# Redoing the written order of five queues in a fused attention and FFN kernel on eight cores

## The chip, the cores and the metric

The kernel runs on all 8 cores of one Trainium2 chip, each with its own four sequences and no exchange between them. The time is device microseconds of the slowest core, so whatever lengthens one core's chain lengthens the result.

## The reference

Per sequence, x and ctx are 64 x 512 float32. `xattn` is linear attention with 8 heads of 64; `ffn` is a layer norm and two products whose inputs and weights are rounded to int8 steps per row.

```
x = x + xattn(layernorm(x), ctx, ctx, Wq, Wk, Wv, Wo, bo, g)
x = x + ffn(layernorm(x), gamma, beta, w1, b1, w3, b3)

xattn: qh = softmax(Wq q, over the 64 rows of a head) / 8 ; kh = softmax(Wk k, over the 512 positions)
       context = kh vh^T ; out = Wo (context^T qh) + bo ; out / |out| * g * 8
ffn:   h = layernorm(x)*gamma + beta ; h = q8(h) q8(w1)^T + b1 ; h = gelu(h) ; q8(h) q8(w3)^T + b3
       q8(a) = round(a / s) * s with s = max|a| of the row / 127
```

## The kernel before

A core holds four sequences b = 0 to 3. Each goes through the same stages. The guards (line 1074) are eight products per sequence whose row maxima DVE takes (`maximum`, lines 750 and 752); the maxima are transposed to X (`k_row`, `q_rows`) and used inside the real logits (1112 to 1116). ACT takes exponentials (`exp`, 486); `kv` (1129) multiplies them with the transposed context into G; ACT copies G out (`kv_copy`, 492); `m_rows` (1141) folds Wv and Wo in; DVE normalises (`m_sums`, `m_normalise`) into Mblk. `attend` (1159, four blocks j) multiplies by the q exponentials, and DVE divides (`head_sums` 777, `divide` 784); POOL adds the heads (`halve`). Two sequences form a group g, whose 128 x 512 rows then go through the FFN: group 0 inside the attention of the last sequences, group 1 after the last `attend`.

The order on each engine is written out by hand as one list of calls per engine (POOL, ACT, DVE, PE), and SyncE issues its DMAs in a list of its own. An engine executes its list strictly in that order; semaphores make each call wait for its inputs, so a call that has to wait also holds all calls behind it. `POOL_STEPS` and `CONST_V` only number the calls so that others can wait for them. `keep_warm` (1266) puts 128 x 512 products of zeros between real work on PE ("fillers"); their results are not read.

The names that the steps below touch:

- At the start, `prep_c(0)` (ACT) makes the high half of ctx 0 and `c_lo0` (DVE, 718) the low half; `wk_hi` (ACT, 435) copies Wk; `guard(0, 0)` needs these. `wk_lo0` (DVE, 701) and `c_again` (ACT, 459: a second copy of ctx b, out of `c_rows`) are needed by the first logits only. `identity_copy("identb")` needs POOL's `ident1`. `rsqrt("p0", ...)` ends in `nmr`, with which ACT makes the q input of sequence 0 (`prep_q(0)`).
- The second FFN weight, w3 (1 MB), is loaded into `c_rows`, over the ctx rows, when they are no longer needed. SyncE therefore waits ahead of that DMA (line 255) for `c_lo0`, for all three `c_lo` on POOL, and for every `prep_c` and every `c_again` on ACT.
- `weight_max(1, 0)` (DVE, 809) is the first reader of w3, and waits for its landing:

```
            def weight_max(i, p):
                if p == 0:
                    dve.wait_ge(w_in[i], 16)
```

- `attend(1, 0)` waits for `divide(0, 3)` and for `m_normalise(1, 1)`, both on DVE.
- In the FFN, `ffn_bias` (1238) starts the accumulation with a diagonal product, `ffn_matmul` (1254) adds the four blocks; for group 1 each comes in two halves of 256 columns.

Of the kernel before, what the change touches and what calls it, by code (L numbers as in the profile page):

```python
# [18 lines left out]
F32 = mybir.dt.float32  # L19
# [9 lines left out]
P = 128  # L29
# [11 lines left out]
WARM_MATMULS = 11  # L41
# [12 lines left out]
    "warm", "magic", "neg_magic", "identb", "wk_lo0", "q_sel", "g8", "ident16",  # L54
# [24 lines left out]
def build(nc, x2, c2, ctxT, xg, wq2, wk2, wv, woT, bo, g2, rowsB, w1, w3, out):  # L79
# [14 lines left out]
    with ExitStack() as es:  # L94
# [172 lines left out]
        def _(pool):  # L267
# [94 lines left out]
            memset("ones_c0", cA[0][C:KK, :].bitcast(F32), 1.0)  # L362
            memset("ident", ident[:, :], 0.0)
            memset("M0", Mblk[0][:, :, :], 0.0)
            memset("nmk0", nmk[:, :, :, :], 0.0)
            memset("nmq0", nmq[:, :, :, :], 0.0)
            affine("ident1", ident, ALU.not_equal, 1.0, 0, [-1, P], 1)
            memset("ones_c3", cA[3][C:KK, :].bitcast(F32), 1.0)
            memset("hsel", hsel[:, :], 1.0)
            memset("ones_c2", cA[2][C:KK, :].bitcast(F32), 1.0)  # L370
            memset("M1", Mblk[1][:, :, :], 0.0)
            wk_lo1()
            memset("ones_c1", cA[1][C:KK, :].bitcast(F32), 1.0)
            wq_lo()
            affine("hsel1", hsel, ALU.is_ge, 0.0, C * GUARD, [1, HID], -C)
            memset("A1", Aext[C:KK, :, C:C + 1], 1.0)
            memset("A0", Aext[0:C, :, C:C + 1], 0.0)
            memset("M0a", Mblk[0][0:C, :, P:P + 1], 1.0)
            memset("M1a", Mblk[1][0:C, :, P:P + 1], 1.0)
            affine("hsel2", hsel, ALU.is_ge, 0.0, C - 1 - C * GUARD, [-1, HID], C)  # L380
            c_lo(1)
            memset("M0b", Mblk[0][C:P, :, P + 1:MW], 1.0)
            memset("A2", Aext[C:KK, 1:H, 0:C], 0.0)
            c_lo(2)
            q_n(1)
            memset("M1b", Mblk[1][C:P, :, P + 1:MW], 1.0)
            q_lo(1)
            q_n(2)
            c_lo(3)
            q_lo(2)  # L390
            halve(0, 0, 1)
            weight_rows(0, 0)
            halve(0, 0, 2)
            halve(0, 0, 3)
            weight_rows(0, 1)
            q_n(3)
            weight_rows(0, 2)
            weight_rows(0, 3)
            halve(0, 1, 1)
            halve(0, 1, 2)  # L400
            halve(0, 1, 3)
            q_lo(3)
# [7 lines left out]
            weight_rows(1, 0)  # L410
            weight_rows(1, 1)
            halve(2, 0, 1)
            residual_bias(0)
            weight_rows(1, 2)
            halve(2, 0, 2)
            weight_rows(1, 3)
# [15 lines left out]
        def _(act):  # L432
# [129 lines left out]
            exp(0, 0)  # L562
            exp(0, 1)
            prep_c(1)
            prep_c(2)
            a_copy(0)
            exp(0, 2)
            prep_c(3)
            q_again(0)
            exp(0, 3)  # L570
            a_copy(1)
# [4 lines left out]
            exp(0, 5)  # L576
            exp(0, 6)
            k_row(1)
            exp(0, 7)
            exp(1, 0)  # L580
            exp(1, 1)
            c_again(2)
            exp(1, 2)
            q_again(1)
            q_rows(1)
            exp(1, 3)
            c_again(3)
            prep_q(2)
            q_again(2)
            exp(1, 4)  # L590
            scales_copy(0)
            kv_copy(1)
            exp(1, 5)
            k_row(2)
            exp(1, 6)
            exp(1, 7)
            prep_q(3)
            q_again(3)
            exp(2, 0)
            exp(2, 1)  # L600
            q_rows(2)
            exp(2, 2)
            square(0)
            exp(2, 3)
            weight_copy(0, 0)
            kv_copy(2)
            inverses_copy(0)
            exp(2, 4)
# [16 lines left out]
            weight_copy(0, 1)  # L625
            weight_copy(1, 0)
            diagonal(0, 0)
            first_round(0)
            square(2)
            transposed(0, 0, 0)  # L630
            transposed(0, 0, 1)
            square_last()
            weight_copy(1, 1)
            gelu_table()
            first_gelu()
            variance(1)
            scales_copy(1)
            first_round(1)
            diagonal(1, 0)
            inverses_copy(1)  # L640
            transposed(1, 0, 0)
            transposed(0, 1, 0)
            diagonal(0, 1)
            transposed(0, 1, 1)
            gelu_half(0)
            gelu_half(1)
            diagonal(1, 1)
# [3 lines left out]
        def _(dve):  # L651
# [246 lines left out]
            const("neg_magic", dve.memset(magic[:, 1:2], -ROUND16))  # L898
            identity_copy("identb", identb)
            c_lo0()  # L900
            wk_lo0()
            input_stats(0)
            maximum(0, 0)
            maximum(0, 1)
            input_moments(0)
            maximum(0, 2)
            maximum(0, 3)
            rsqrt("p0", "w", "seed", "s", "q1", "q2", "r", "y")
# [4 lines left out]
            q_sel()  # L913
            input_moments(1)
            rsqrt("p1", "w", "seed", "s")
            maximum(0, 4)
            input_stats(2)
            maximum(0, 5)
            maximum(0, 6)
            maximum(0, 7)  # L920
            rsqrt("p1", "q1")
            input_stats(3)
            maximum(1, 0)
            rsqrt("p1", "q2", "r", "y")
            maximum(1, 1)
            input_shift("p1")
            input_moments(2)
            maximum(1, 2)
            maximum(1, 3)
            input_moments(3)  # L930
            weight_max(0, 0)
            rsqrt("p2", "w")
            m_sums(0)
            m_normalise(0, 0)
            rsqrt("p2", "seed")
            maximum(1, 4)
            m_normalise(0, 1)
            rsqrt("p2", "sq")
            maximum(1, 5)
            rsqrt("p2", "s", "q1")  # L940
            weight_max(0, 1)
            head_sums(0, 0)
            rsqrt("p2", "q2")
            maximum(1, 6)
            divide(0, 0)
            g_scale()
            rsqrt("p2", "r", "y")
            maximum(1, 7)
            weight_max(0, 2)
            maximum(2, 0)  # L950
            weight_max(0, 3)
            input_shift("p2")
            weight_scale(0)
            maximum(2, 1)
            head_sums(0, 1)
            divide(0, 1)
            identity_copy("ident16", ident16)
            maximum(2, 2)
            maximum(2, 3)
            weight_inverse(0)  # L960
            head_sums(0, 2)
            maximum(2, 4)
            divide(0, 2)
            m_sums(1)
            maximum(2, 5)
            m_normalise(1, 0)
            maximum(2, 6)
            maximum(2, 7)
# [3 lines left out]
            maximum(3, 0)  # L972
            weight_max(1, 0)
            weight_max(1, 1)
            head_sums(1, 0)
            divide(1, 0)
            maximum(3, 1)
            weight_max(1, 2)
            head_sums(1, 1)
            maximum(3, 2)  # L980
            divide(1, 1)
            rsqrt("n0", "seed")
            maximum(3, 3)
            weight_max(1, 3)
            head_sums(1, 2)
            divide(1, 2)
            rsqrt("n0", "sq", "s")
            head_sums(1, 3)
            maximum(3, 4)
            rsqrt("n0", "q1")  # L990
            divide(1, 3)
# [4 lines left out]
            maximum(3, 6)  # L996
            maximum(3, 7)
            rsqrt("n0", "q2")
            weight_scale(1)
            rsqrt("n0", "r")  # L1000
            head_sums(2, 0)
            divide(2, 0)
            rsqrt("n1", "seed", "sq", "s")
            rsqrt("n0", "y")
            weight_inverse(1)
            rsqrt("n1", "q1", "q2")
            normalise(0)
            rsqrt("n1", "r", "y")
            normalise(1)
            head_sums(2, 1)  # L1010
            divide(2, 1)
            ffn(0, "x1", "nm")
            head_sums(2, 2)
            rsqrt("r0", "w", "seed", "s")
            divide(2, 2)
            rsqrt("r0", "q1", "q2")
            ffn(0, "x1g")
            rsqrt("r0", "r")
            m_sums(3)
            rsqrt("r0", "y")  # L1020
            m_normalise(3, 0)
            head_sums(2, 3)
            m_normalise(3, 1)
# [3 lines left out]
            ffn(0, "s1")  # L1027
            divide(3, 0)
            head_sums(3, 1)
            ffn(0, "inv1")  # L1030
            divide(3, 1)
            head_sums(3, 2)
            divide(3, 2)
# [6 lines left out]
            heads_last(3, 2)  # L1040
            square_last(2)
            heads_last(3, 1)
# [433 lines left out]
```

## Time and profile before

| | us |
|---|---|
| median of 3 runs | 96.21 (96.14 to 96.47) |
| the profiled execution | 96.2 |
| its span, first to last instruction, slowest core (core 2) | 94.5 |
| spans of the other cores | 94.3 to 94.4 |
| PE busy | 90.9, 96% |
| DVE busy | 75.1, 79% |
| ACT busy | 57.3, 61% |
| POOL busy | 53.0, 56% |
| granted TensorE clock, all cores | 1.00 |

1.7 us of the execution lie outside the span. The chain of waits is PE for 89% of the span. A stretch in which PE is the chain is one in which its list is executed with next to no gap; a saving there is a saving of PE work, or of one of the few places where PE waits. Times in the rows are us from the span's start. In the chain of waits, consecutive pieces on PE tile the time: 0.23 for one 128 x 512 pass of the guards and of the logits (a logits call has two), 0.43 for each half of a `kv` call.

### The profile page before, as it was taken

Reading aid. Unit: us, or ns where it says so; the run is one execution under the profiler, and the core shown is the slowest. Engines: PE = TensorE matmul, PEld = TensorE weight load, DVE = VectorE, ACT = ScalarE, POOL = GpSimd, SP = SyncE. Lnnn points to the kernel's source line nnn. Section 1 sums busy time; section 2 is a strip of 40 time slices with the busy share of each in tenths; the row PEclk is TensorE's granted clock in tenths of the full one; section 3 lists DMA queues with packets and bytes.
Section 4 is the critical chain, followed back from the end, with each engine's and each line's share of the span. In section 5 each row is a group of like instructions: output and inputs, shape, how many; then the busy total and the mean of one; then the engine's idle time right before and its main releaser. Section 6 shows DMA issues by size and latency. Waiting matters only on the chain.

```text
span 94.5 us, 1735 instructions; the slowest of 8 cores (94.3 to 94.5 us)
## 1 busy us (share of the span) xinstructions
PE 90.9 (96%) x559; PEld 59.6 (63%) x563; DVE 75.1 (79%) x221; ACT 57.3 (61%) x122; POOL 53.0 (56%) x72
## 2 busy tenths in 40 slices
PE   4976999999999999999999999999899999999998
PEld 1322574466854878877678777758897355665562
DVE  1099999989999689996965988789979889935940
ACT  5514399588746965955467785463769965476300
POOL 6899838426000898899675736789788100059100
DMA  0699996000000049993000000000000000000023
GB/s 21 189 170 276 204 327 260 0 0 7 3 0 0 0 121 358 297 243 104 0 0 0 0 7 0 0 0 0 0 0 3 0 7 0 0 0 0 0 111 111
DMA packets 2810, 6.66 MB, mean 71 GB/s; under 512 B 498, under 2 KB 1138, under 8 KB 2418
## 3 DMA queue, kind: packets, MB, share of 16 engines
q1 hardware_dynamic: 2802, 6.56, 24.6%
q8 instruction: 4, 0.07, 0.3%
q14 instruction: 4, 0.03, 0.2%
HBM read 6.04 MB, written 0.52 MB: 69 GB/s over the span
## 4 chain that ended last, share of the span: by engine, by line
PE 89%; POOL 4%; DVE 3%; ACT 1%; issue 1%; POOLq 0%
PE G L1129 15%; PE U L1159 14%; PE U L1266 14%; PE A L1074 8%; PE B L1112 4%; PE B L1115 4%; PE B L1113 4%; PE B L1116 4%; PE G L1141 3%; PE G L1266 3%; PE A L1254 2%; PE A L1238 2%; PE A L1159 2%; PE B L1254 2%; PE B L1238 2%; PE X L1173 1%
## 5 line engine op out<-in xcount | busy, mean ns | idle before, releaser
L1129 PE MATMUL G<-Ek,cT 128*65 128x512 f32 x32 | 16.3, 592 | 0.0
L1159 PEld LDWEIGHTS U<-Mblk,Eq 128*128 128x128 f32 x112 | 14.2, 190 | 2.6 <-issue 1.7
L1159 PE MATMUL U<-Mblk,Eq 128*128 128x130 f32 x112 | 15.2, 278 | 0.3 <-ACT Eq L486 0.3
L1266 PE MATMUL U<-warm 128*128 128x512 bf16 x59 | 15.2, 379 | 0.1
L486 ACT ACTIVATE Ek<-B 128x512 f32<-128x512 f32 x16 | 9.2, 592 | 6.9 <-PE B L1113 6.7
L750 DVE TENSOR_REDUCE nmk<-A 128x1 bf16<-128x512 f32 x16 | 10.8, 678 | 0.7 <-PE A L1074 0.5
L752 DVE TENSOR_REDUCE nmq<-A 128x8 bf16<-128x512 f32 x16 | 10.7, 681 | 0.3 <-PE A L1074 0.2
L486 ACT ACTIVATE Eq<-B 128x512 f32<-128x512 f32 x16 | 9.0, 590 | 3.0 <-PE B L1116 2.7
L1266 PEld LDWEIGHTS U<-warm 128*128 128x128 bf16 x63 | 6.0, 98 | 6.6 <-issue 1.7
L784 DVE TENSOR_TENSOR V<-U,rs 128x512 f32<-128x512 f32 x14 | 9.6, 686 | 0.3
L1074 PE MATMUL A<-cS,wkS 128*128 128x512 f32 x16 | 8.4, 545 | 1.4 <-DVE nmk L750 0.7
L318 POOL TENSOR_TENSOR t<-V 128x512 f32<-128x512 f32 x6 | 8.0, 1335 | 3.0 <-DVE V L784 2.9
L1266 PE MATMUL G<-warm 128*128 128x512 bf16 x24 | 7.8, 469 | 1.3 <-DVE magic L898 1.3
L305 POOL TENSOR_SCALAR qn<-x_rows,ry_p,nmr 64x512 f32<-64x512 f32 x3 | 2.3, 764 | 11.2 <-DVE nmr L742 8.0
L360 POOL TENSOR_TENSOR xr<-xr,Ek 128x512 f32<-128x512 f32 x2 | 2.5, 1274 | 10.2 <-ACT Ek L506 10.2
L1115 PE MATMUL B<-qS,wqS 128*128 128x512 f32 x16 | 8.1, 506 | 0.0
L1112 PE MATMUL B<-wkS,cS 128*128 128x512 f32 x16 | 7.9, 492 | 0.0
L1074 PE MATMUL A<-wqS,qS 128*128 128x512 f32 x16 | 7.5, 473 | 0.0
L777 DVE RECIPROCAL rs<-U 128x8 f32<-128x8 f32 x14 | 2.9, 204 | 5.0 <-PE U L1159 4.8
L1116 PE MATMUL B<-qA,wqA 72*128 72x512 f32 x16 | 6.4, 398 | 0.0
L1113 PE MATMUL B<-wkA,cA 65*128 65x512 f32 x16 | 6.3, 397 | 0.0
L1074 PEld LDWEIGHTS A<-cS,wkS 128*128 128x128 f32 x16 | 3.0, 189 | 4.3 <-DVE nmk L750 1.2
(175 smaller groups left out, 200.3 us busy)
## 6 DMA issues: line engine op xcount, KB each, us to landing
fw_raw<-w SPq DMA_DIRECT2D x1, 1024.0 KB, 7.1
c_rows<-w SPq DMA_DIRECT2D x1, 1024.0 KB, 5.5
ffn_rows<-rowsB SPq DMA_DIRECT2D x1, 1024.0 KB, 9.7
c_rows<-c SPq DMA_DIRECT2D x4, 128.0 KB, 5.4
x_rows<-x SPq DMA_DIRECT2D x4, 128.0 KB, 5.3
xr<-xg SPq DMA_DIRECT2D x2, 256.0 KB, 6.0
cT<-ctxT SPq DMA_DIRECT2D x1, 390.0 KB, 6.2
wk_raw<-wk SPq DMA_DIRECT2D x1, 256.0 KB, 3.0
```

What stands on the lines that cost most here:

```text
L486: act.activation(dst, B[n % 2][:, :], ACT.Exp).then_inc(exp_a, 1)
L750: ins = dve.tensor_reduce(nmk[:, b, n, GUARD:KK], guard_bank(i), AX, ALU.max, negate=True)
L752: ins = dve.tensor_reduce(nmq[:, b, n - 4, GUARD:KQ], guard_bank(i).rearrange("p (h d) -> p h d", h=H), AX, ALU.max, negate=True)
L784: dve.tensor_tensor(V[j // 2][:, j % 2, :, :].rearrange("p (q h) c -> p q h c", q=NP), u_buffer(b, j)[:, :].rearrange("p (q s) -> p q s", ...
L1074: pe.matmul(guard_bank(i), lhsT, rhs, start=True, stop=True).then_inc(guard_t, 1)
L1112: pe.matmul(bank, cS[b][:, cols], wkS[:, :], start=True, stop=False)
L1113: last = pe.matmul(bank, cA[b][:, cols], wkA[b % 2][:, :], start=False, stop=True)
L1115: pe.matmul(bank, wqS[:, cols], qS[b][:, :], start=True, stop=False)
L1116: last = pe.matmul(bank, wqA[:, cols], qA[b][:, :], start=False, stop=True)
L1129: last = pe.matmul(G[0:KK, :], cT[:, b, j, :], Ek[b % 2][:, j, :], start=j == 0, stop=j == NJ - 1)
L1159: last = pe.matmul(bank[:, q * UW:q * UW + MW], Eq[b][:, q, j * P:(j + 1) * P], Mblk[b % 2][:, q, :], start=True, stop=True)
L1266: pe.matmul(bank[:, 0:512], warm[:, 0:P], warm[:, :], start=True, stop=True)
```

## The change

`ffn_bias` and `ffn_matmul` get a parameter `half` and issue one half per call, so that group 1's two halves could be apart; the list calls the halves one behind the other. The lists of POOL, ACT, DVE and PE are written in a new order; no real work is added or taken out. SyncE's list is as before. The fillers number 87 before and after: 11 + 2 + 2 + 5 + 4 at the start, 3 in the head, 48 in the tail and 12 behind the last product before; 10 + 2 + 3 + 5 + 4, 3, 47 and 13 now.

```diff
-WARM_MATMULS = 11
+WARM_MATMULS = 10
 POOL_STEPS = [
-    "ones_c0", "ident", "M0", "nmk0", "nmq0", "ident1", "ones_c3", "hsel", "ones_c2", "M1", "wk_lo1", "ones_c1",
+    "nmq0", "M0", "nmk0", "M0b", "M0a", "ident", "ident1", "A1", "A2", "ones_c3", "M1", "M1a", "hsel", "ones_c0",
...
-            def ffn_bias(g, i):
+            def ffn_bias(g, i, half):
...
-                for half in range(1 + g):
-                    pe.matmul((B[1], A)[g][:, half * 512:half * 512 + width], diag[2 * g + i],
-                              (b1s, x1b[g][:, :])[i][:, half * width:(half + 1) * width], start=True, stop=False)
+                pe.matmul((B[1], A)[g][:, half * 512:half * 512 + width], diag[2 * g + i],
+                          (b1s, x1b[g][:, :])[i][:, half * width:(half + 1) * width], start=True, stop=False)
-            def ffn_matmul(g, i):
+            def ffn_matmul(g, i, half):
...
             prep_c(0)
-            c_again(0)
             wk_hi()
             wq_hi()
-            c_again(1)
+            c_again(0)
             k_row(0)
...
             maximum(2, 5)
-            m_normalise(1, 0)
-            maximum(2, 6)
-            maximum(2, 7)
+            weight_max(1, 0)
             head_sums(0, 3)
             m_normalise(1, 1)
             divide(0, 3)
```

On DVE, at the start of the program (warm, magic: constants; cS0: `c_lo0`; wkA0: `wk_lo0`; pst: the statistics of x 0; nmk: `maximum`), before:

```order
L898 MEMSET magic 128x1
L710 CAST identb<-ident 128x128
L718 TENSOR_TENSOR cS0<-c_rows,cS0 64x512
L701 TENSOR_TENSOR wkA0<-wk_raw,wkS 64x512
L731 BN_STATS pst<-x_rows 64x6
L750 TENSOR_REDUCE nmk<-A 128x1 x2
L735 MEMSET gap 128x1
```

And now:

```order
L898 MEMSET magic 128x1
L718 TENSOR_TENSOR cS0<-c_rows,cS0 64x512
L710 CAST identb<-ident 128x128
L731 BN_STATS pst<-x_rows 64x6
L750 TENSOR_REDUCE nmk<-A 128x1
L735 MEMSET gap 128x1
```

`c_lo0` now stands ahead of the identity's copy, and `wk_lo0` has left the place ahead of the first maximum (it stands behind the fourth).

On DVE, around the first reader of w3 (`fw_am<-c_rows`: `weight_max(1, p)`; nmq and nmk: `maximum`; V1<-U,rs0 and V1<-U,rs1: `divide(0, 2)` and `divide(0, 3)`; Mblk1: `m_normalise(1, h)`), before:

```order
L752 TENSOR_REDUCE nmq<-A 128x8
L768 TENSOR_TENSOR Mblk1<-G,rz 64x4x64
L752 TENSOR_REDUCE nmq<-A 128x8 x2
L777 RECIPROCAL rs1<-U 128x8
L768 TENSOR_TENSOR Mblk1<-G,rz 64x4x64
L784 TENSOR_TENSOR V1<-U,rs1 128x512
L750 TENSOR_REDUCE nmk<-A 128x1
L809 TENSOR_REDUCE fw_am<-c_rows 128x1 x2
L777 RECIPROCAL rs0<-U 128x8
```

And now:

```order
L784 TENSOR_TENSOR V1<-U,rs0 128x512
L752 TENSOR_REDUCE nmq<-A 128x8
L809 TENSOR_REDUCE fw_am<-c_rows 128x1
L777 RECIPROCAL rs1<-U 128x8
L768 TENSOR_TENSOR Mblk1<-G,rz 64x4x64
L784 TENSOR_TENSOR V1<-U,rs1 128x512
L752 TENSOR_REDUCE nmq<-A 128x8 x2
```

The first `weight_max` of w3 moved from behind `divide(0, 3)` and `maximum(3, 0)` to ahead of `head_sums(0, 3)`, `m_normalise(1, 1)`, `divide(0, 3)` and the last two maxima of sequence 2.

On ACT, around the last of the four `c_again` calls (cA2, cA3; GTs: `kv_copy(1)`; qA1<-X: `q_rows(1)`), before:

```order
L486 ACTIVATE Ek1<-B1 128x512
L459 ACTIVATE cA2<-c_rows 64x512
L486 ACTIVATE Ek1<-B0 128x512
L465 ACTIVATE qA1<-x_rows,nmr,ry_p1 64x512
L479 ACTIVATE qA1<-X 8x512
L486 ACTIVATE Ek1<-B1 128x512
L459 ACTIVATE cA3<-c_rows 64x512
```

And now:

```order
L486 ACTIVATE Ek0<-B0 128x512
L459 ACTIVATE cA3<-c_rows 64x512
...
L479 ACTIVATE qA1<-X 8x512
L492 ACTIVATE GTs<-G 65x512
L459 ACTIVATE cA2<-c_rows 64x512
L465 ACTIVATE qA3<-x_rows,nmr,ry_p2 64x512
L501 ACTIVATE swB0<-X 128x512
```

`c_again(3)` went up, `c_again(2)` down: it is now the last of the four and stands behind `kv_copy(1)`, which waits for `kv(1, 3)` on PE. On PE, `kv(1, 3)` moved up ahead of `logits(1, 4)` and `weight_scales(0)`, and `guard(3, 0)`, `guard(3, 1)` and `q_rows(2)` moved from ahead of `attend(1, 0)` to behind it. In the tail, the single fillers between group 1's bias and its products (lines 1238 and 1254, both layers) are gone, and the numbers at other places are 6, 1, 4, 4, 10, 10, 6, 2, 3, 1 in the order of the list, where they were 3, 3, 3, 6, 10, 9, 1, 6, 1, 3, 2, 1. ACT's load of the Gelu table moved up ahead of `weight_copy(1, 0)`, and DVE's `tr_1` ahead of `f` of group 0.

## Rows read from the trace of the kernel before

**Rows 1.** The page: GB/s by slice of the span; shares of the chain of waits.
```profile
GB/s 21 189 170 276 204 327 260 0 0 7 3 0 0 0 121 358 297 243 104 0 0 0 0 7 0 0 0 0 0 0 3 0 7 0 0 0 0 0 111 111
...
PE 89%; POOL 4%; DVE 3%; ACT 1%; issue 1%; POOLq 0%
```

**Rows 2.** Timeline of the start, core 2: start, duration, engine, instruction, [idle before <-releaser].
```profile
1.27 4.32 PE L1266 MATMUL G<-warm 128*128 128x512 bf16 x11 [1.27 <-DVE magic L898]
...
4.48 0.63 ACT L435 ACTIVATE wkS<-wk_raw 128x512 fp32r<-128x512 f32 x1
...
4.89 0.63 DVE L710 CAST identb<-ident 128x128 bf16<-128x128 f32 x1 [3.66 <-POOL ident L275]
...
6.29 0.74 PE L1074 MATMUL A<-cS,wkS 128*128 128x512 f32 x2 [0.70 <-DVE cS L718]
...
6.87 0.68 DVE L731 BATCH_NORM_STATS2 pst<-x_rows 64x6 f32<-64x512 f32 x1
...
7.48 1.27 DVE L750 TENSOR_REDUCE nmk<-A 128x1 bf16<-128x512 f32 x2
...
8.20 0.50 PE L1074 MATMUL A<-cS,wkS 128*128 128x512 f32 x1 [0.73 <-DVE nmk L750]
...
11.55 0.15 DVE L742 SCALAR_TENSOR_TENSOR nmr<-pmv,ry_p 64x1 f32<-64x1 f32 x1
```

**Rows 3.** Landing of Wk, counted from its issue at 1.4: core 2, then core 3.
```profile
DMA to landing us min/median/max: 3.0/3.0/3.0
...
DMA to landing us min/median/max: 4.2/4.2/4.2
```

**Rows 4.** Landing of x 0, counted from its issue at 2.0: core 2, core 3.
```profile
DMA to landing us min/median/max: 3.5/3.5/3.5
...
DMA to landing us min/median/max: 4.3/4.3/4.3
```

**Rows 5.** Timeline of the middle, core 2: w3's DMA, a `kv_copy`, DVE to w3's reader.
```profile
33.15 0.33 SPq L255 DMA_DIRECT2D c_rows<-w  x1
...
33.57 0.59 ACT L492 ACTIVATE GTs<-G 65x512 f32<-65x512 f32 x1
...
38.94 0.21 DVE L777 RECIPROCAL rs<-U 128x8 f32<-128x8 f32 x1
39.18 0.43 DVE L768 TENSOR_TENSOR Mblk<-G,rz 64x256 f32<-64x256 f32 x1
39.64 0.69 DVE L784 TENSOR_TENSOR V<-U,rs 128x512 f32<-128x512 f32 x1
...
40.85 1.27 DVE L809 TENSOR_REDUCE fw_am<-c_rows 128x1 f32<-128x512 f32 x2
```

**Rows 6.** Landing of w3 (L255), counted from its issue at 33.1: core 0, core 2.
```profile
DMA to landing us min/median/max: 7.1/7.1/7.1
...
DMA to landing us min/median/max: 5.5/5.5/5.5
```

**Rows 7.** Chain of waits, core 2, middle and end: start, duration, piece.
```profile
32.24 0.44 PE X L1182 x4
32.68 0.86 PE G L1129 x2
...
35.36 0.62 PE G L1141 x16
35.97 0.34 PE X L1083 x4
...
38.01 0.90 PE U L1159 x8
...
39.85 0.46 PE A L1074 x2
...
40.53 1.08 PE U L1159 x8
...
91.43 2.59 PE U L1266 x12
```

More of the change, by code:

```diff
@@ L53 @@
 CONST_V = [
-    "warm", "magic", "neg_magic", "identb", "wk_lo0", "q_sel", "g8", "ident16",
+    "warm", "magic", "neg_magic", "identb", "wk_lo0", "q_sel", "ident16", "g8",
 ]
@@ L562, in _ @@
             exp(0, 0)
+            prep_c(1)
+            a_copy(1)
             exp(0, 1)
-            prep_c(1)
+            q_again(0)
+            c_again(1)
+            exp(0, 2)
             prep_c(2)
             a_copy(0)
-            exp(0, 2)
-            prep_c(3)
-            q_again(0)
             exp(0, 3)
-            a_copy(1)
             q_rows(0)
@@ L576, in _ @@
             exp(0, 5)
+            k_row(1)
             exp(0, 6)
-            k_row(1)
             exp(0, 7)
             exp(1, 0)
+            c_again(3)
+            q_again(1)
             exp(1, 1)
-            c_again(2)
[L583 to L589, printed above, removed]
+            exp(1, 2)
+            prep_c(3)
+            exp(1, 3)
+            prep_q(2)
+            q_rows(1)
+            kv_copy(1)
+            c_again(2)
+            q_again(3)
+            scales_copy(0)
             exp(1, 4)
-            scales_copy(0)
-            kv_copy(1)
             exp(1, 5)
+            exp(1, 6)
             k_row(2)
-            exp(1, 6)
             exp(1, 7)
-            prep_q(3)
-            q_again(3)
             exp(2, 0)
             exp(2, 1)
+            q_again(2)
             q_rows(2)
@@ L924, in _ @@
-            rsqrt("p1", "q2", "r", "y")
             maximum(1, 1)
+            rsqrt("p1", "y")
+            maximum(1, 2)
             input_shift("p1")
+            maximum(1, 3)
             input_moments(2)
-            maximum(1, 2)
-            maximum(1, 3)
+            weight_max(0, 0)
+            weight_max(0, 1)
             input_moments(3)
-            weight_max(0, 0)
+            m_sums(0)
             rsqrt("p2", "w")
-            m_sums(0)
             m_normalise(0, 0)
-            rsqrt("p2", "seed")
+            m_normalise(0, 1)
@@ L936, in _ @@
             maximum(1, 4)
-            m_normalise(0, 1)
-            rsqrt("p2", "sq")
             maximum(1, 5)
-            rsqrt("p2", "s", "q1")
-            weight_max(0, 1)
+            rsqrt("p2", "seed", "sq")
+            weight_max(0, 2)
             head_sums(0, 0)
-            rsqrt("p2", "q2")
+            divide(0, 0)
             maximum(1, 6)
-            divide(0, 0)
-            g_scale()
-            rsqrt("p2", "r", "y")
+            weight_max(0, 3)
+            rsqrt("p2", "s", "q1", "q2", "r")
@@ L961, in _ @@
+            m_sums(1)
+            m_normalise(1, 0)
             head_sums(0, 2)
-            maximum(2, 4)
             divide(0, 2)
-            m_sums(1)
             maximum(2, 5)
-            m_normalise(1, 0)
-            maximum(2, 6)
-            maximum(2, 7)
+            weight_max(1, 0)
             head_sums(0, 3)
@@ L987, in _ @@
             rsqrt("n0", "sq", "s")
+            maximum(3, 3)
+            weight_max(1, 3)
             head_sums(1, 3)
+            divide(1, 3)
             maximum(3, 4)
-            rsqrt("n0", "q1")
-            divide(1, 3)
             maximum(3, 5)
@@ L1284, in _ @@
             guard(0, 2)
-            keep_warm("start", 2)
+            keep_warm("start", 3)
             guard(0, 3)
@@ L1320, in _ @@
             logits(1, 1)
-            guard(1, 6)
             attend(0, 0)
             kv(1, 0)
+            guard(1, 6)
+            guard(1, 7)
             logits(1, 2)
             logits(1, 3)
-            guard(1, 7)
+            guard(2, 0)
+            attend(0, 1)
             kv(1, 1)
-            guard(2, 0)
+            guard(2, 1)
             q_rows(1)
             kv(1, 2)
-            guard(2, 1)
+            guard(2, 2)
+            kv(1, 3)
+            guard(2, 3)
             logits(1, 4)
-            guard(2, 2)
-            attend(0, 1)
-            weight_scales(0)
-            kv(1, 3)
-            logits(1, 5)
-            guard(2, 3)
-            attend(0, 2)
             guard(2, 4)
             m_rows(1)
-            k_row(2)
+            weight_scales(0)
+            attend(0, 2)
+            logits(1, 5)
             guard(2, 5)
             logits(1, 6)
+            k_row(2)
+            attend(0, 3)
+            logits(1, 7)
             guard(2, 6)
-            logits(1, 7)
             guard(2, 7)
-            attend(0, 3)
             logits(2, 0)
             logits(2, 1)
-            guard(3, 0)
-            guard(3, 1)
-            q_rows(2)
             attend(1, 0)
@@ L1356, in _ @@
             logits(2, 2)
-            guard(3, 2)
-            kv(2, 1)
-            attend(1, 1)
-            kv(2, 2)
-            guard(3, 3)
-            logits(2, 3)
+            q_rows(2)
+            kv(2, 1)
+            guard(3, 0)
+            guard(3, 1)
+            attend(1, 1)
+            logits(2, 3)
+            kv(2, 2)
+            guard(3, 2)
             weight_transposes(0, 0)
@@ L1366, in _ @@
             logits(2, 4)
+            guard(3, 3)
+            logits(2, 5)
             weight_inverses(0)
@@ L1369, in _ @@
             guard(3, 4)
-            logits(2, 5)
             logits(2, 6)
@@ L1375, in _ @@
             logits(2, 7)
+            logits(3, 0)
             guard(3, 6)
-            logits(3, 0)
             guard(3, 7)
@@ L1380, in _ @@
             attend(2, 0)
-            q_rows(3)
             kv(3, 0)
             logits(3, 2)
+            q_rows(3)
+            attend(2, 1)
             kv(3, 1)
-            attend(2, 1)
             logits(3, 3)
```

226 lines of the change are left out of this document (115 added, 111 removed), and 8 rows, old and new, of the table POOL_STEPS.

## The prediction

> **What bounds the kernel now.** I read the page first, for the bound: the chain of waits is PE for 89% of the span [rows 1], and the table above has PE busy for 96%. Then the chain itself: from the first logits to the last filler its pieces on PE stand end to end, and few are longer than their kind. PE's list is executed nearly without a gap. So a shorter wait on another engine counts for nothing by itself; what counts is the sum of PE's work and the moments at which PE may do nothing. The change adds no work, takes none out and leaves the fillers at 87, so its price is the difference of PE's waits. I looked for them in three stages: the start, where PE waits for others by the timeline [rows 2]; the middle, where the lists were shuffled most; and the tail. Since the time is that of the slowest core, and both start and middle hang on DMA landings, I read the landings of the same DMAs on every core [rows 3, 4, 6].
>
> **The start: -1.0 us, between -0.2 and -1.3.** Before, DVE waits for POOL's identity until 4.89, then runs the identity copy, `c_lo0`, `wk_lo0` and the statistics of x 0 (6.87), and the first maximum starts at 7.48; the first guard on PE waited 0.70 for `c_lo0` and started at 6.29 [rows 2]. Now `c_lo0` heads the list. It needs only `prep_c(0)`, which is done ahead of `wk_hi`'s row, so `c_lo0` and the identity copy (0.7 and 0.6) are through by about 5.3. The first guard then waits for `wk_hi`: that started at 4.48, when Wk had landed (1.4 + 3.0 [rows 3]), and ends at 5.1: 1.1 us earlier than 6.29 less a small delay. The statistics wait for x 0, landed at 2.0 + 3.5 = 5.5 [rows 4], and the first maximum follows 0.61 later, at 6.2: 1.3 earlier than 7.48. `wk_lo0`, now behind the fourth maximum, gives 0.6 of that back on the way to `nmr`, which comes about 0.75 earlier than 11.55; the first logits, which need `wk_lo0` and the row of maxima, gain about 1.1. I carry -1.1 for core 2. Where Wk lands after 4.2 and x 0 after 4.3, as on core 3, the statistics can start only at 6.4 instead of 6.9, and with `wk_lo0` in its new place -0.2 to -0.3 is left. For core 0 (Wk 3.0, x 0 3.7) it is about -1.0, and this is the value I take, because core 0 is one of the two that decide below.
>
> **The middle: +3.6 us on the core whose w3 lands last, +2.0 where it lands first.** The DMA of w3 writes over the ctx rows, so SyncE holds it until all `c_lo` and all `c_again` calls are done. Before, that was at 33.15; the first reader stood at 40.85, 7.7 us later, and waited for nothing [rows 5]. Landing takes 5.5 us on core 2 and 7.1 on cores 0 and 3 (the other five lie between) [rows 6]. Now `c_again(2)` is the last to be done: ACT runs it behind `kv_copy(1)`, which waits for `kv(1, 3)` on PE. I count from the end of that product, T, with L for the landing.
>
> The path through the DMA: `kv_copy` starts at once (33.57, where its product ended at 32.68 + 0.86 = 33.54 [rows 5, 7]) and with `c_again` takes 1.1; SyncE issues within 0.1. So the data is there at T + 1.2 + L. DVE's list stands at `weight_max(1, 0)` until then. Behind it come `head_sums(0, 3)`, the second half of `m_normalise(1)` and `divide(0, 3)`; the four take 0.64, 0.24, 0.46 and 0.69 from start to start [rows 5]: 2.0. Before, `attend(1, 0)` got going 0.39 after `divide(0, 3)` had ended at 39.64 + 0.69 = 40.33 (its piece is 40.53 with 1.08, of which 0.90 is its work [rows 5, 7]). So it can start at about T + 3.7 + L.
>
> The path on PE from T to `attend(1, 0)`: five guards at 0.23, six logits at twice that, two `attend` at 0.90, one `m_rows` at 0.62, one `weight_scales` at 0.44, one `k_row` at 0.34 [rows 7]: 7.2.
>
> PE therefore idles for L - 3.5: 3.6 us at L = 7.1, 2.0 at 5.5. DVE reaches the reader early: `attend(0, 2)` ends at T + 2.9, and `head_sums`, `divide` and `maximum(2, 5)` bring it to T + 4.6, while the data comes at T + 8.3. Nothing on PE is left to fill the gap: `guard(3, 0)`, `guard(3, 1)` and `q_rows(2)` now stand behind `attend(1, 0)`, and the list is strict. The count holds wherever T lies, so what the start saves and what this path costs add up. One thing goes the other way: before, PE waited 0.2 at this same `attend` (1.08 against 0.90), and the 3.6 contains that, so -0.2.
>
> By the Trainium skill ("DMA: Bandwidth & Descriptors", section "Anatomy of one DMA — SWDGE (gpsimd) path") a DMA, there one that GpSimd issues, costs a fixed 2.0 us and its bytes at 436 GB/s; my estimate for 1 MB from that page is 4.4 us, by which the wait would be 0.9 and the whole change -0.3. The trace does not agree, with 5.5 to 7.1 for this very DMA on eight cores at once, and the rows decide.
>
> **The rest of the middle: 0, between -0.3 and +0.3.** After `attend(1, 0)` the calls on PE are the same with small swaps, and PE stays the chain; ACT, POOL and DVE are shifted along with it.
>
> **The tail: 0, between -0.2 and +0.3.** A filler costs 0.216 (12 in 2.59 [rows 7]). Up to `residual_transpose(1)` there are 15 fillers before and now, from there to group 1's first transpose 26, with the same real calls, so PE gets to both as long after the attention as before. The two fillers taken out between bias and products save 0.43, one more between the layers takes 0.22 back, so the last product ends 0.2 earlier. But 13 fillers follow instead of 12: PE's list ends where it did (91.43 + 2.59 = 94.02 before [rows 7]), and its end closes the span. Were the end that of the stores alone, 0.2 would be won; were ACT late with the halves that it now does in another order, PE would wait, hence +0.3.
>
> **Sum.** Core 0: -1.0 + 3.6 - 0.2 + 0 + 0 = +2.4 us. Core 3, with the same landing and a smaller gain at the start: +3.1. Core 2: -1.1 + 2.0 - 0.2 = +0.7. The profiled execution's 96.2 equals the median, 96.21, and the slowest core counts: 96.2 + 2.4 = **98.6 us**. I stay with core 0's sum rather than core 3's since which cores are late at the start may change.
>
> **The rivals.**
>
> *A short landing.* At 358 GB/s, DMA's best slice [rows 1], 1 MB takes 2.9 us with no latency at all; the quickest core shows 5.5. Put this case between, at 4.4: the wait is 0.9, the sum -1.0 - 0.2 + 0.9 = -0.3, the time 95.9. It decides for faster once L is under 4.7. Against it: eight cores, none under 5.5. At 5.5 on every core the time would be 97.0. The page named above would have the 4.4.
>
> *No wait at all (faster).* If w3's issue comes out earlier than I count, only the start is left: 96.2 - 1.0 - 0.2 = 95.0. This needs L = 3.5, or an issue some 3 us earlier; that `c_again(2)` stands behind `kv_copy(1)` speaks against the latter.
>
> *The clock falls in the wait (slower still).* The granted clock is 1.00 throughout, and the longest idle time of PE in the rows is 0.73 [rows 2]; 3.6 us of idleness isn't in the trace. After the idleness at the start, the first 11 fillers took 4.32, 0.39 each, most of them at the 1.2 GHz level, against 0.216 at 2.4 GHz [rows 2, 7]. If the wait brought the lower level back and it had to be left in the same way, PE would lose 11 x 0.177 = 1.9: 100.5. The Trainium skill ("TensorE: Matmul & The Clock Gate", section "Why this matters for your kernels") warns of idle gaps between bursts for this reason; no run here shows one yet.
>
> **How the numbers follow.** Forecast (w3's wait on the late cores, 97.6 to 99.4): 0.65. The clock on top of it: 0.12. A short or middling landing: 0.12, a third of that under break-even. No wait: 0.08. Other ways to end at no change: 0.03. Faster by over 0.3%: 0.08 + 0.04 = 0.12; within 0.3% (about what a measurement of this kernel can tell from no change): 0.05; slower: 0.83. The range 96.4 to 100.3 takes in the middling landings and the start's bounds, and leaves out the faster cases and the worse part of the clock's.
>
> **What would show it.** In the changed kernel's trace: the first guard about 1 us earlier on cores with an early Wk, hardly earlier on the others; DVE idle ahead of line 809, released by the DMA into `c_rows`, for 2 us and more, unequal between cores; PE idle ahead of the first `attend` of sequence 1 for about L - 3.5; spans that differ between cores by a microsecond and more, longest where w3 landed last; the last filler as long after the last `attend` as before. I am wrong if w3's DMA goes out before ACT's second `kv_copy`, if it lands in under 4.7 us everywhere, or if the start gives over 2 us.

## The result, and the profile after

| us | before | after |
|---|---|---|
| median (lowest to highest) | 96.23 (96.14 to 96.47), 6 runs | 102.09 (101.56 to 103.55), 6 runs |
| the profiled execution | 96.2 | 102.14 |
| its span, slowest core | 94.5 (core 2) | 100.4 (core 4) |
| spans of the other cores | 94.3 to 94.4 | 94.6 to 99.8 |

The changed kernel takes 1.059 times as long (95% interval 1.056 to 1.062). Ratios and their intervals, here and below, leave out executions over 1.5% above the fastest of the same kernel. The prediction was 98.6 (96.4 to 100.3): the direction came as forecast, but the loss is 5.9 us where 2.4 was forecast, and the time lies outside the range.

The first view is the list of cores of the changed kernel: span, mean granted clock.

```profile
core 0: 94.6 us, clock 1.000
core 1: 99.2 us, clock 0.983
core 2: 99.8 us, clock 0.983
core 3: 95.6 us, clock 1.000
core 4: 100.4 us, clock 0.966
core 5: 97.0 us, clock 0.982
core 6: 97.9 us, clock 0.983
core 7: 98.4 us, clock 0.983
```

Before, all cores were within 0.2 us of one another at a clock of 1.000. Now they differ by up to 5.8 us, and the mean clock comes in three values: 1.000, 0.982 to 0.983 and 0.966. The page of the slowest core shows where the clock is lower (busy tenths of PE, then the granted clock, 40 slices of 2.5 us):

```profile
PE   4989899999999997089999999999989999999999
...
PEclk9999999999999999955799999999999999999999
```

In the 17th slice (40.2 to 42.7) PE stands still, and in the three behind it the clock is down. The chain of waits of the same core ends that idle time (start, duration, piece):

```profile
32.28 0.60 ACT GTs L492
32.88 0.52 ACT cA L459
...
33.61 7.26 DMA c_rows<-w
...
40.89 0.69 DVE fw_am L809
41.58 0.11 DVE rs L777
...
41.72 0.43 DVE Mblk L768
...
42.18 0.70 DVE V L784
...
43.02 2.07 PE U L1158 x8
```

This is the predicted path piece by piece: `kv_copy(1)`, `c_again(2)`, the landing of w3, then `weight_max(1, 0)`, `head_sums(0, 3)`, the second half of `m_normalise(1)` and `divide(0, 3)`, then `attend(1, 0)`. The issue comes only 0.5 later than before, where it was at 33.15 [rows 5]. What came forward is the reader: DVE stands at it from 36.8 on (it is idle for 4.05 ahead of 40.89), where it reached it at 40.85 and found w3 there. The last piece was not in the sum: the eight products take 2.07, where they took 0.90 [rows 7]. In the timeline of PE (start, duration, instruction, [idle before <-releaser]) the wait and the last `attend` on core 0, the wait on core 3, both on core 4, and the wait on core 5:

```profile
40.18 1.13 PE L1158 MATMUL U<-Mblk,Eq 128*128 128x130 f32 x8 [1.05 <-DVE V L784]
...
70.64 1.06 PE L1158 MATMUL A<-Mblk,Eq 128*128 128x130 f32 x8
...
41.25 1.13 PE L1158 MATMUL U<-Mblk,Eq 128*128 128x130 f32 x8 [1.54 <-DVE V L784]
...
43.02 2.07 PE L1158 MATMUL U<-Mblk,Eq 128*128 128x130 f32 x8 [3.51 <-DVE V L784]
...
76.45 1.06 PE L1158 MATMUL A<-Mblk,Eq 128*128 128x130 f32 x8
...
40.98 1.39 PE L1158 MATMUL U<-Mblk,Eq 128*128 128x130 f32 x8 [1.60 <-DVE V L784]
```

w3's landings on cores 0, 3, 4 and 5 are 4.8, 5.3, 7.3 and 5.3 us. On all eight cores PE's idle time is the landing less 3.7 to 3.8. From the start of `attend(1, 0)` to the end of the last `attend` core 0 takes 70.64 + 1.06 - 40.18 = 31.5, core 4 34.5: the same list of work, 3.0 us more. Core 3 takes 31.5 like core 0, and cores 1, 2, 5, 6 and 7 take 33.1 to 33.2, 1.6 to 1.7 more. The longest wait is not the dearest: core 2 waited 3.90 and lost 1.7 behind it, core 4 waited 3.51, lost 3.0 and ended last. The stretches of core 4 say why (length; busy us of PE, of its weight loads PEld, of DVE, ACT and POOL; granted clock; DMA share; GB/s):

```profile
42.00:43.00 1.00, 0.00 (x0) 0.01 (x1) 0.97 (x3) 0.00 (x0) 0.00 (x0) 0.66 0.91 303
43.00:44.00 1.00, 0.98 (x4) 1.00 (x5) 1.00 (x3) 0.00 (x0) 0.98 (x1) 0.50 0.98 401
44.00:46.00 2.00, 2.00 (x9) 1.38 (x7) 1.20 (x4) 0.00 (x0) 1.77 (x3) 0.50 0.15 53
46.00:48.00 2.00, 2.00 (x8) 1.13 (x8) 0.06 (x1) 0.00 (x0) 1.76 (x3) 0.50 0.02 4
48.00:50.00 2.00, 2.00 (x7) 0.98 (x6) 0.20 (x1) 1.86 (x9) 0.22 (x1) 0.71 0.00 0
```

The clock fell to 0.50, the 1.2 GHz level, while PE was idle (42.3, from the 0.66), and stayed there until 49.2 (from the 0.71), although PE was busy from 43.02 on. 6.1 us of busy PE at half speed are 3.1 us lost, about the 3.0 between cores 4 and 0.

The start (first guard, first logits): the logits of the kernel before on core 2, then cores 0 and 2 of the changed kernel, where Wk landed after 3.2 and 3.9:

```profile
11.42 0.47 PE L1112 MATMUL B<-wkS,cS 128*128 128x512 f32 x1
```

```profile
5.38 0.70 PE L1073 MATMUL A<-cS,wkS 128*128 128x512 f32 x2
...
10.49 0.47 PE L1111 MATMUL B<-wkS,cS 128*128 128x512 f32 x1
```

```profile
6.11 0.93 PE L1073 MATMUL A<-cS,wkS 128*128 128x512 f32 x2 [0.39 <-ACT wkS L435]
...
11.18 0.47 PE L1111 MATMUL B<-wkS,cS 128*128 128x512 f32 x1
```

Before, every core had its first guard at 6.29 to 6.39 (core 2 in [rows 2]) and its first logits at 11.42 to 11.44. Now the logits come at 10.49 to 11.18, on core 4 at 10.85.

**The sum for core 4**, against core 2 of before (first logits 11.42, the end of the last `attend`, in the row below, 71.23, so 59.81 between): the start -0.57; the wait +3.51; the lower clock +2.97 (34.49 against core 0's 31.52); the rest of the middle +0.37 (66.66 - 59.81 less these two); behind the last `attend` -0.35 (shown below, by the run with the new tail alone). Together +5.9, and the spans differ by 100.4 - 94.5 = 5.9.

```profile
70.17 1.06 PE L1159 MATMUL A<-Mblk,Eq 128*128 128x130 f32 x8
```

### The profile page after: what moved, and what is told of

The parts are those of the page before. It is cut to its first block, busy times and chain, and to the rows that moved or that the text cites. A ratio compares the mean times of both kernels' runs of the same rounds, so it can differ in the third digit from the quotient of the medians.

```text
span 100.4 us, 1737 instructions; the slowest of 8 cores (94.6 to 100.4 us)
## 1 busy us (share of the span) xinstructions
PE 94.1 (94%) x559; PEld 61.0 (61%) x563; DVE 75.5 (75%) x221; ACT 57.7 (58%) x122; POOL 53.4 (53%) x72
## 4 chain that ended last, share of the span: by engine, by line
PE 81%; DMA 11%; DVE 3%; issue 1%; SPq 1%; ACT 1%; DVEq 0%
PE G L1128 15%; PE U L1262 13%; PE U L1158 12%; DMA c_rows<-w 7%; PE A L1073 6%; PE B L1111 4%; PE B L1112 3%; DMA x_rows<-x 3%; PE B L1114 3%; PE B L1115 3%; PE G L1262 3%; PE G L1140 2%; PE A L1236 2%; PE X L1172 2%; PE A L1158 2%; PE A L1250 2%
## 5 line engine op out<-in xcount | busy, mean ns | idle before, releaser
L1158 PE MATMUL U<-Mblk,Eq 128*128 128x130 f32 x112 | 16.2, 290 | 3.8 <-DVE V L784 3.5
L1158 PEld LDWEIGHTS U<-Mblk,Eq 128*128 128x128 f32 x112 | 14.8, 200 | 5.3 <-DVE Mblk L768 3.9
L1128 PE MATMUL G<-Ek,cT 128*65 128x512 f32 x32 | 17.9, 643 | 0.0
L1073 PE MATMUL A<-cS,wkS 128*128 128x512 f32 x16 | 9.4, 605 | 0.5 <-ACT wkS L435 0.3
L1111 PE MATMUL B<-wkS,cS 128*128 128x512 f32 x16 | 8.5, 529 | 0.3 <-issue 0.3
L296 POOL TENSOR_TENSOR cS<-c_rows,cS 64x512 fp32r<-64x512 f32 x3 | 3.9, 1301 | 7.3 <-ACT cS L449 7.3
L479 ACT ACTIVATE qA<-X 8x512 fp32r<-8x512 f32 x4 | 2.4, 588 | 9.1 <-PE X L1089 9.1
L1073 PE MATMUL A<-wqS,qS 128*128 128x512 f32 x16 | 6.7, 469 | 0.0
L311 POOL TENSOR_TENSOR qS<-qn,qS 64x512 fp32r<-64x512 f32 x3 | 3.8, 1271 | 4.8 <-ACT qS L455 4.6
```

What stands on the lines that cost most here:

```text
L1073: pe.matmul(guard_bank(i), lhsT, rhs, start=True, stop=True).then_inc(guard_t, 1)
L1111: pe.matmul(bank, cS[b][:, cols], wkS[:, :], start=True, stop=False)
L1128: last = pe.matmul(G[0:KK, :], cT[:, b, j, :], Ek[b % 2][:, j, :], start=j == 0, stop=j == NJ - 1)
L1158: last = pe.matmul(bank[:, q * UW:q * UW + MW], Eq[b][:, q, j * P:(j + 1) * P], Mblk[b % 2][:, q, :], start=True, stop=True)
```

## The experiments

The theory after this reading: the new wait for w3 costs its idle time and, on top, the time that PE then runs at the lower clock; the rest of the change is worth next to nothing. The rivals: the clock falls for another reason than the idle time; w3 is late in any case and the wait only moves; the loss sits in the rest of the new order. Intervals are 95%, ratios to the kernel before.

**The reader moved back (e1).**

```diff
             maximum(2, 5)
-            weight_max(1, 0)
             head_sums(0, 3)
...
             head_sums(1, 1)
+            weight_max(1, 0)
             weight_max(1, 1)
```

> Changed kernel, weight_max(1, 0) alone moved back on DVE, behind head_sums(1, 1); c_again(2) stays late, so w3 is issued as late as now (33.2 to 33.9) and lands in 4.8 to 7.6. Theory (DVE list stands at w3's first reader, PE idles for it, and the clock falls in that idle time): PE's idle ahead of attend(1, 0) goes from 1.05 to 3.90 to under 0.3 on every core, the granted clock is 1.00 on every core, and what is left is the start (-0.25 to -0.95 by core), the tail (-0.17) and some +0.3 in the middle: 95.6 to 96.4 us. Rival A (the clock falls because of how PE's work is arranged, not because of the wait): cores at 0.97 to 0.98 stay, 97.5 to 99. Rival B (the wait only moves to another place, since w3 is still late): idle of a microsecond and more at attend(1, 1), 98 or more.

Measured: 95.98 us (95.76 to 97.01), ratio 0.998 (0.995 to 1.001). Clock 1.000 on all cores, spans 93.7 to 94.1, no wait over 0.25 at `attend(1, 0)`, with landings of 5.2 to 7.2. So the wait doesn't move to another place, the rest of the new order costs next to nothing, and moving one line on DVE back takes away the whole loss, the clock's part included. Whether it is the idle time that brings the clock down, or something else about the wait, e3 decides. From the first logits to the end of the last `attend` core 2 takes 70.93 - 10.84 = 60.1, against 59.8 before: the rest of the middle is +0.3.

**The other end of the wait: the copy moved up (e2).**

```diff
             exp(1, 1)
+            c_again(2)
             exp(1, 2)
...
             kv_copy(1)
-            c_again(2)
             q_again(3)
```

> Changed kernel, c_again(2) alone moved up on ACT, behind exp(1, 1), so that w3 can be issued when c_lo(3) on POOL ends (29.6 to 30.3 in the changed kernel's trace) instead of 33.2 to 33.9; weight_max(1, 0) stays ahead of head_sums(0, 3). Theory: PE's idle was L - 3.75, L being w3's landing; with the issue 3.4 earlier it is L - 7.1, so 0 to 0.5 for landings of 4.8 to 7.6, no fall of the clock: 95.6 to 96.8 us. Rival B (w3 started earlier meets other transfers and lands later by as much, or ACT loses by the earlier copy): idle of 1 us and more stays, 98 and more.

Measured: 96.51 us (95.97 to 97.19), ratio 1.002 (0.998 to 1.005); clock 1.000 on all cores. w3 goes out at 29.9 to 30.4; DVE still waits at the reader on three cores, 0.55 to 0.69, but PE has no wait over 0.25 at `attend(1, 0)`. So mending either end removes the wait. This is more than undoing a move: with `c_again(3)` now earlier on ACT, the issue comes some 3 us ahead of the 33.15 of the kernel before, and e9 below shows that the early reader costs time at that issue, too.

**PE kept busy in the wait (e3).**

```diff
             logits(2, 1)
+            keep_warm("wait", 16)
             attend(1, 0)
```

> Changed kernel with 16 more products of zeros (into the X bank) ahead of attend(1, 0) on PE, 16 x 0.216 = 3.5 us at the 2.4 GHz level: the wait for w3 stays, PE is busy in it. Theory (the clock falls because PE is idle): granted clock 1.00 on every core, attend(1, 0) starts when w3's path ends or when the fillers end, whichever is later (at most 0.4 later than now, on a core with a short landing 2.4 later), all spans within about 1 us of one another, the time the changed kernel's less the 3.0 us that the clock cost on its slowest core: 98.8 to 99.6 us. Rival (the fall does not come from PE being idle): clock of 0.97 to 0.98 on some cores stays, 101.5 to 103 us.

Measured: 100.69 us (100.07 to 102.16), ratio 1.042 (1.036 to 1.048). The time missed its range by about a microsecond, but the disputed part is clear. The list of cores, and the timeline of PE on core 1 at `attend(1, 0)`:

```profile
core 1: 99.1 us, clock 1.000
...
core 7: 99.5 us, clock 1.000
```

```profile
41.69 1.89 PE L1264 MATMUL X<-warm 128*128 128x512 bf16 x8
43.91 0.80 PE L1158 MATMUL U<-Mblk,Eq 128*128 128x130 f32 x5 [0.33 <-DVE V L784]
```

The clock is 1.000 on all eight cores. w3 landed on core 1 after 7.5 and `attend(1, 0)` came as late as on the slowest cores of the changed kernel, but from there to the last `attend` it takes 75.41 - 43.91 = 31.5, as on the undisturbed core 0 above; on core 7, too. So the fall comes from PE's idle time, not from the wait for w3. The profiled execution is the longest of the four, 102.16, and on its slowest core, 7, time went at the start: PE waits 0.69 ahead of the first guard, and the work after it runs at the lower level (two fillers take 1.08, where they took 0.60 on core 2 of the kernel before):

```profile
1.27 4.45 PE L1264 MATMUL G<-warm 128*128 128x512 bf16 x10 [1.27 <-DVE magic L898]
6.40 1.19 PE L1073 MATMUL A<-cS,wkS 128*128 128x512 f32 x2 [0.69 <-ACT wkS L435]
7.40 1.08 PE L1264 MATMUL G<-warm 128*128 128x512 bf16 x2
...
12.73 0.47 PE L1111 MATMUL B<-wkS,cS 128*128 128x512 f32 x1
```

Its logits come 1.3 later than before's. Why the other three, 100.07 to 100.94, are above the expected 99.6, isn't known.

**The wait planted in the kernel before (e4).**

```diff
             exp(1, 1)
-            c_again(2)
             exp(1, 2)
...
             kv_copy(1)
+            c_again(2)
...
             maximum(2, 7)
+            weight_max(1, 0)
             head_sums(0, 3)
...
             maximum(3, 0)
-            weight_max(1, 0)
```

> Kernel before with the two moves alone: c_again(2) behind kv_copy(1) on ACT, weight_max(1, 0) ahead of head_sums(0, 3) on DVE; start, tail and the order on PE as before. Theory: idle ahead of attend(1, 0) of L - 3.5 (1.3 to 4.1 for L of 4.8 to 7.6), the clock falling on most cores (1.7 or 3.0 us), so 96.2 + 3.6 - 0.2 + 3.0 = 102.6 us, between 101.3 and 103.7. Rival (what costs is the rest of the new order, the start, PE's list or the tail): 97 to 99.5 us.

Measured: 102.19 us (101.5 to 103.21), ratio 1.058 (1.051 to 1.064), the changed kernel's own. Cores and waits of PE at `attend(1, 0)` for cores 2, 3 and 6:

```profile
core 2: 101.5 us, clock 0.966
core 3: 97.0 us, clock 1.000
...
core 6: 100.0 us, clock 0.983
```

```profile
44.70 1.64 PE L1159 MATMUL U<-Mblk,Eq 128*128 128x130 f32 x6 [4.17 <-DVE V L784]
...
43.10 1.13 PE L1159 MATMUL U<-Mblk,Eq 128*128 128x130 f32 x8 [2.58 <-DVE V L784]
...
44.56 1.85 PE L1159 MATMUL U<-Mblk,Eq 128*128 128x130 f32 x7 [4.05 <-DVE V L784]
```

Two lines moved make the whole loss. The clock's price again comes as nothing (core 3, 30.8 from `attend(1, 0)` to the last `attend`'s end), 1.5 (core 6, 32.3) and 2.9 (core 2, 33.7).

**Each of the two lines alone (e9: only the reader; e10: only the copy), in the kernel before.**

> Kernel before with weight_max(1, 0) alone moved ahead of head_sums(0, 3); c_again(2) stays early, so w3 is issued at 33.15. Theory: w3 is there at 33.15 + L, the first attend of sequence 1 can start 2.4 later (0.7 for weight_max, the rest for head_sums, m_normalise, divide and the way to PE), PE is there at 40.5, so idle L - 4.9: 0 to 2.8 for landings of 4.8 to 7.7. Whether the clock falls in that is open: idle times of 1.6 did it on one core, 2.6 on another did not. 97 to 100.5 us, spread over a microsecond between executions. Rival (an early reader alone costs nothing, since before's issue was early enough): 96.2 us.

Measured: 99.4 us, ratio 1.028 (1.022 to 1.034), between 98.02 and 99.43; one execution of 234.8 us, in which PE ran far slower on all cores (the last 12 fillers take 7.48 in the timeline of its core 1, against 2.75 on core 0 of the kernel before), is left out, and as it was the profiled one, no rows show the other three. The early reader costs 1.8 to 3.2 us even with before's issue; in the two longer executions the slowest core's mean clock is 0.983, in the shortest all are at 1.000.

> Kernel before with c_again(2) alone moved behind kv_copy(1); the reader stays behind maximum(3, 0), where DVE reached it at 40.85. Theory: w3 is issued at 34.9 and there at 39.7 to 42.6; DVE waits up to 1.8 at the reader, behind it stands head_sums(1, 0), needed by attend(1, 1), which PE reaches some 2 us after attend(1, 0): PE idles 0 to 1, no fall of the clock: 96.2 to 97.2 us. Rival (a late issue alone is enough for the whole loss): 101 us and more.

Measured: 96.75 us (96.42 to 97.03), ratio 1.005 (1.003 to 1.007), clock 1.000. On core 1 DVE waits 1.4 at the reader, and PE at `attend(1, 1)`, as expected. The late issue alone costs 0.5, so the two moves together cost more, 6.0 in e4, than the sum of each alone:

```profile
44.50 0.71 PE L1159 MATMUL U<-Mblk,Eq 128*128 128x130 f32 x4 [0.48 <-DVE V L784]
```

**The tail alone (e6) and the last fillers (e7), in the kernel before.** e6 has the new numbers of fillers and the new order of ACT, DVE and PE behind the attention; e7 is

```diff
             ffn_matmul(1, 1)
-            keep_warm("tail", 12)
```

> Kernel before with the new tail alone (fillers 6, 1, 4, 4, 10, 10, 6, 2, 3, 1 and 13 at the end, the order of ACT from weight_copy(1, 0) on, tr_1 ahead of f of group 0 on DVE). Theory: last attend to the end of PE's list is 22.63 instead of 22.80, all other times as before: 96.2 - 0.17 = 96.0 us. The prediction had 0 for it (-0.2 to +0.3). Rival (the new order of ACT makes PE wait for a half): 96.3 to 96.5 us.

> Kernel before without the 12 fillers behind the last product; their results are not read. The prediction took PE's end (94.02) for what closes the span, with the stores just as late. If only PE's end closed it, the span would end with the last product's DVE step and its store: the last store is issued at 92.5, and takes 1.8 to land, so 94.3: 96.2 us, no change, and fillers behind the last product cost nothing up to there. Rival (the stores end earlier, PE's fillers close the span): 95 us or less, about 0.2 us for each of the last fillers.

Measured: e6 95.86 us (95.83 to 95.88), ratio 0.996 (0.995 to 0.997); e7 96.24, ratio 1.001 (1.000 to 1.002). The last two stores of e6, then of e7 (start, duration, issue; in e7 as in the kernel before):

```profile
91.26 0.82 SPq L231 DMA_DIRECT2D out<-x_rows  x2
```

```profile
91.64 0.82 SPq L231 DMA_DIRECT2D out<-x_rows  x2
```

The fillers behind the last product cost nothing: without them the time is the same, so the stores (1.8 us to land) close it. They go out 0.38 earlier with the new tail, and the time falls by 0.35. The gain is twice the 0.17 expected. By the chain of waits (core 0), one filler less ahead of the last product is worth 0.22, and a short wait of PE at the last transposes, 0.17 with the bias behind it, is gone. This is the one part of the change that gains by itself, and e6 beats both kernels.

**The start alone (e5), and the old start in e1's kernel (e11).** e5 puts the new order of the start (DVE to `q_lo0`, POOL's first 29 calls, `c_again(0)` and `c_again(1)`, the fillers) into the kernel before; e11 puts before's into the kernel of e1.

> Kernel before with the new start alone (c_lo0 first on DVE, wk_lo0 behind the fourth maximum, POOL's first 29 calls and the places of c_again(0) and c_again(1) as in the changed kernel, start fillers 10 + 2 + 3 + 5 + 4); middle and tail as before. Theory: the first logits, 11.42 on all cores before, come at 10.5 to 11.2 and differ by core with the landing of Wk; the slowest core sets the time, so the gain is that core's, 0.2 to 0.6 us: 95.6 to 96.1 us as a median, with a wider spread than before (executions up to 97), since nothing now hides a late Wk. Rival (the prediction's -1.0 holds for the time): 95.2 us. Rival (no gain, the next wait is as late): 96.2 us with before's narrow spread.

> The kernel of e1 (new middle and tail, reader of w3 back) with before's start: DVE to q_lo0, POOL's first 29 calls, c_again(0), c_again(1), and the start fillers 11 + 2 + 2 + 5 + 4. Theory: the new start wins 0.3 to 0.9 on most cores but leaves the time to the core with the latest Wk or the latest rise of PE's clock, and so gives a spread; with the old start all cores reach the first logits at 11.42 and the executions agree within 0.3 us. The tail's -0.35 stays, the middle is worth 0 to +0.3: 95.8 to 96.2 us. Rival (the new start is worth its gain in the time too): 96.3 us and more, above e1's 95.98.

Measured: e5 96.7 us (96.62 to 96.80), ratio 1.005 (1.004 to 1.006); e11 97.86 us (97.75 to 97.92), ratio 1.017 (1.015 to 1.018). Both expectations missed. In e5 the first logits come at 10.69 to 11.17, earlier on all cores, but the first `attend` at 25.23 to 25.71 instead of 25.1: in between, the chain of waits (core 6) lies on DVE from 9.10 to 25.20, for instance

```profile
14.81 0.60 DVE nmq L752
15.41 0.60 DVE pst L731
16.01 1.88 DVE nmq L752 x3
```

and on e11's core 1 it goes over DVE from 15.92 to 21.05 in the same way, and PE idles 0.69 for a maximum at 34.99. So the start's gain exists only together with the new order behind it, and that order loses 1.9 us with the old start (97.86 against 95.98). That it is DVE's part of the order which has to match is read from these chains; no run changes DVE's list alone. As a pair, start and middle are worth 95.98 - 95.86 = +0.1: nothing.

**Two tries to mend the start of e1's kernel: Wk's DMA ahead of ctx 0's (e8), 12 fillers instead of 10 (e12).**

> The kernel of e1 (weight_max(1, 0) back behind head_sums(1, 1)) with the first two DMAs of SyncE swapped: Wk at 0.8, ctx 0 at 1.4. Theory (what is left of the start hangs on Wk's landing, 3.0 to 4.2 after its issue): wk_hi can start 0.6 earlier, prep_c(0) and c_lo0 come 0.6 later at 4.1 to 4.8 and end about 5.5; first guard 5.1 to 5.6 on every core instead of 5.4 to 6.0, first logits 0.2 to 0.5 earlier on the slowest core: 95.4 to 95.8 us. Rival (the landings of all DMAs shift with the order, or x 0 is the next late one): as e1, 96.0 us.

> The kernel of e1 with 12 products of zeros at the start instead of 10. Where 10 of them took 4.45 (all at the lower level) PE stopped at 5.7 and waited for the first guard; in two profiles the guards and the fillers between them then went on at the lower level until about 10.5 and the first logits came at 12.5 and 12.7. Theory: with 12 PE is busy until the guard, the clock is up by 7 on every core, no first logits after 11.3: the highest executions come down from 97.0 to 96.4, median 95.8 to 96.0 us. Rival (on cores with a low clock two more fillers only push the guard back by up to 0.9): 96.2 to 96.6 us.

Measured: e8 97.59 us (96.94 to 98.34), ratio 1.014 (1.010 to 1.018), worse, against the expectation; in its profile the slowest core is one with the lower level at the start (first logits at 12.45, the others at 10.46 to 11.47). In the three longest of the six executions the slowest cores have a mean clock of 0.982; no profile shows where it fell. e12 96.15 (95.92 to 96.75), ratio 0.999 (0.998 to 1.001): the highest came down from e1's 97.0, the median didn't; in its profile two cores have their first logits at 11.37 and 11.80, against the expectation. This leaves open whether the two fillers help.

## Why the prediction was wrong

1. **"DVE's list stands at `weight_max(1, 0)` until then", PE idles L - 3.5: right.** Measured L - 3.75 on all eight cores. L was taken from before, 5.5 to 7.1; it came at 4.8 to 7.6, so 3.6 was forecast and 3.5 (core 4) to 3.9 (core 2) measured on the late cores. That the figures agree so closely is in part luck: the landing was up to 0.5 longer than taken, and the path behind it shorter (on core 4 `attend(1, 0)` starts 2.15 after the landing, where 2.5 was counted). e1, e2 and e4 show that this wait is the cause. The estimate of 4.4 from the fixed cost and rate of the Trainium skill ("DMA: Bandwidth & Descriptors", section "Anatomy of one DMA — SWDGE (gpsimd) path") is below every landing seen here, 4.8 and more.
2. **The sum's missing term: PE's work behind the wait.** This step failed. The sum took it at the 2.4 GHz level and so put nothing for the clock; on core 4 it ran at the 1.2 GHz level for 6.1 us, worth 3.0 of the 5.9. The prediction had the mechanism as a rival ("the clock falls in the wait") with 0.12 and 1.9 us. In all six executions the slowest core was one whose mean clock was 0.966, the most expensive case. The price was mis-sized because it was taken from the eleven fillers of the start, 4.3 us with 1.9 lost; here up to 6.1 us ran at half speed. And the chance was too low: an idle time several times longer than any between PE's instructions in the trace, on eight cores of which the worst counts, was, in hindsight, no unlikely case. The Trainium skill warns of idle gaps between bursts ("TensorE: Matmul & The Clock Gate", section "Why this matters for your kernels"); these runs agree, since the lower level came back behind PE's idle time in them, and not where fillers filled it (e3). But it came back behind an idle time of only 1.60 (core 5), too, and not behind one of 2.58 (core 3 of e4).
3. **The start, -1.0: mis-sized.** -0.93 on core 0, as forecast for it, but -0.57 on the core that decided, 4, and -0.24 on core 2. What was counted for a late Wk, -0.2 to -0.3, came as counted (core 2, and core 3 with -0.31); what failed was which landing to take. "Core 0 is one of the two that decide" was read from before's landings; they aren't a property of the core: Wk took 3.0 on core 2 before and 3.9 after. The start gives the time no more than the core that ends last gains, and e5 and e11 show that it isn't separable from the order behind it.
4. **The rest of the middle, 0 (-0.3 to +0.3):** +0.3 by e1, the edge of the range, and +0.37 in core 4's sum.
5. **The tail, 0, "its end closes the span": wrong.** The stores close it (e7), and the tail is worth -0.35 (e6), outside its -0.2 to +0.3.
6. **Range.** 96.4 to 100.3 left out "the worse part of the clock's", which is where the time fell.

## What to carry to other kernels

A wait that stops the bounding engine can cost more than its length (here up to 3.0 us more, on two of eight cores nothing): look at what the engine's clock does behind it, and price that as a term of the sum, not as a rival. Where a time is the slowest of several cores, take each landing as a draw that differs by core and by execution, and price the worst. Try a change of order as a whole: here half of one, the new start, lost 0.5 us in the old order, and the new order lost 1.9 us with the old start. In a list that is executed strictly in order, put what others need ahead of the instruction that waits for a DMA: here one line moved back took off 6 us.

## What had not been expected of the hardware

- The clock's price came in steps (nothing, 1.5 to 1.7, 2.8 to 3.0 us) and not in the order of the idle times: 1.60 idle cost 1.6 (core 5 of the changed kernel), 2.58 nothing and 4.05 only 1.5 (cores 3 and 6 of e4), 3.51 the full 3.0 (core 4 of the changed kernel). On core 5 the clock was still 1.00 when PE started again at 40.98 and fell some 0.7 later (rows of its stretches):

```profile
40.00:41.00 1.00, 0.02 (x1) 0.05 (x1) 0.97 (x3) 0.71 (x2) 0.02 (x1) 1.00 1.00 238
41.00:42.00 1.00, 1.00 (x8) 1.00 (x9) 1.00 (x3) 0.00 (x0) 1.00 (x1) 0.85 1.00 344
42.00:44.00 2.00, 2.00 (x5) 0.87 (x5) 1.22 (x4) 0.00 (x0) 1.73 (x3) 0.50 0.39 123
```

- At the start the granted clock reads 1.00 although 10 fillers take 4.45, 0.44 each, twice the 0.216 of the 2.4 GHz level (core 7 of e3): in that stretch the durations tell the level, the column doesn't.
- One and the same 1 MB DMA, issued within 0.7 us of one another on eight cores, landed after 4.8 to 7.6 us (changed kernel), and which cores were late changed from run to run.
